# Second attention: the last two key tiles' probabilities weighted in full float32, one matmul each

### Which function is being tuned?

```python
def _L1_attn_ref(x, w_qkv, w_out):                # 16 heads of 16, causal
    ...
    scores = jnp.einsum('bqhd,bkhd->bhqk', q, k)
    scores = jnp.where(causal_mask[None, None], scores, NEG)
    attn = jax.nn.softmax(scores, axis=-1)
    out = jnp.einsum('bhqk,bkhd->bqhd', attn, v).reshape(b, s, HIDDEN)
    return out @ w_out
```

### Which lines change?

For key tiles 2 and 3 the transposed bank is copied whole, as float32, into a tile of its own. VectorE makes no low part of it, and TensorE does one float32 matmul per key tile, with `both_parts` read as float32, in place of two fp32r matmuls. Waits on VectorE's third split are replaced by waits on ScalarE's copy (`turn_whole`); the counts of the other two are renumbered. Key tiles 0 and 1 are as before.

```diff
-        pT = [m.pair(f"pT{i}", [P, CAUSAL]) for i in range(2)]
+        pT = [m.pair(f"pT{i}", [P, KEY_AT[2]]) for i in range(2)]
+        whole_pT = [m.sb(f"whole_pT{i}", [P, CAUSAL - KEY_AT[2]]) for i in range(2)]
...
+        WHOLE = TURN_TILES[2]
...
             def weigh(w, k):
                 at = w // GROUP * GROUP * GAP + w % GROUP * BT * P + k * P
-                high, low = both(pT[w % 2], slice(None), slice(KEY_AT[k], KEY_AT[k] + (BT - k) * P))
+                keys = slice(KEY_AT[k], KEY_AT[k] + (BT - k) * P)
+                if k in WHOLE:
+                    keys = slice(keys.start - KEY_AT[2], keys.stop - KEY_AT[2])
+                    return pe.matmul(out_bank[:, k * P:], f32(both_parts[:, at:at + P]), whole_pT[w % 2][:, keys], start=False,
+                                     stop=w % GROUP == GROUP - 1 and k == BT - 1)
+                high, low = both(pT[w % 2], slice(None), keys)
...
-                        pe.wait_ge(turn_read, 3 * g + bank + 1)
+                        if bank < 2:
+                            pe.wait_ge(turn_read, 2 * g + bank + 1)
+                        else:
+                            pe.wait_ge(turn_whole, g + 1)
...
-                pe.wait_ge(turn_read, 3 * g + 3)
+                pe.wait_ge(turn_read, 2 * g + 2)
+                pe.wait_ge(turn_whole, g + 1)
...
-                act.copy(pT[v % 2][0][:, at:at + width], turn_bank[group][:, 0:width]).then_inc(turn_high, 1)
+                if group == 2:
+                    act.copy(whole_pT[v % 2][:, :], turn_bank[group][:, 0:width]).then_inc(turn_whole, 1)
+                else:
+                    act.copy(pT[v % 2][0][:, at:at + width], turn_bank[group][:, 0:width]).then_inc(turn_high, 1)
...
-                dve.wait_ge(turn_high, 3 * (HALF * s + v) + group + 1)
+                dve.wait_ge(turn_high, 2 * (HALF * s + v) + group + 1)
...
-                if turning:
-                    turned(s, v, 2)
```

More of the change, by code:

```diff
@@ L1565, in attention1_phase @@
         exp_done, inverse_ready, probs_ready = m.sem("exp_done"), m.sem("inverse_ready"), m.sem("probs_ready")
-        turn_ready, turn_high, turn_read = m.sem("turn_ready"), m.sem("turn_high"), m.sem("turn_read")
+        turn_ready, turn_high, turn_read, turn_whole = m.sem("turn_ready"), m.sem("turn_high"), m.sem("turn_read"), m.sem("turn_whole")
         weighed = m.sem("weighed")
@@ L1864, in _ @@
             for bank in range(3):
-                turned(0, 0, bank)
+                if bank < 2:
+                    turned(0, 0, bank)
                 peak_of(0, LEAD - 1, bank)
```

### What did one profiled run look like?

How to read it: one execution, slowest core, us unless ns; L and a number is a source line. 1 busy time by engine, 2 the same in 40 slices (tenths; PEclk the granted TensorE clock), 3 DMA queues, 4 the chain that set the end, 5 groups by cost and what they waited for, 6 DMA issues and landing times. The chain is left out here.

```text
span 1558.0 us, 28759 instructions
## 1 busy us (share of the span) xinstructions
PE 1263.6 (81%) x8658; PEld 1104.9 (71%) x8659; DVE 1048.4 (67%) x2721; ACT 882.9 (57%) x2306; POOL 561.6 (36%) x814
## 2 busy tenths in 40 slices
PE   4799999999999999999528863868888886518993
PEld 3798989899998989998416752747666765307882
DVE  6576767767676767777565436578888886595444
ACT  5455656556565656555525544577777785435551
POOL 4122322323132322322026750264545552055772
PEclk9899999999999999999758995979999999558996
DMA  4000000000000000000232343655544400822335
GB/s 132 1 21 1 21 2 20 0 20 0 0 20 0 20 0 20 0 1 1 75 101 75 101 134 89 196 88 67 65 63 63 54 0 1 257 37 72 102 103 192
DMA packets 73275, 86.39 MB, mean 55 GB/s; under 512 B 6992, under 2 KB 65792, under 8 KB 73216
## 3 DMA queue, kind: packets, MB, share of 16 engines
q1 hardware_dynamic: 64000, 60.49, 16.8%
q0 software_dynamic: 9216, 25.18, 5.2%
HBM read 61.52 MB, written 24.12 MB: 55 GB/s over the span
## 5 line engine op out<-in xcount | busy, mean ns | idle before, releaser
L452 POOL TENSOR_TENSOR l0a_probs<-l0a_probs,a_inverse 128x128 f32<-128x128 f32 x64 | 25.7, 402 | 512.8 <-DVE a_inverse L759 512.8
L661 ACT ACTIVATE l0a_probs<-a_score,a_shift 128x128 f32<-128x128 f32 (+3 forms) x256 | 134.2, 527 | 70.1 <-DVE a_shift L754 64.3
L1725 ACT ACTIVATE a_probs<-a_score,a_shift 128x128 f32<-128x128 f32 (+3 forms) x256 | 134.7, 535 | 26.3 <-DVE a_shift L1797 25.2
L1814 DVE TENSOR_TENSOR a_pT_lo<-a_turn,a_pT_hi 128x384 fp32r<-128x384 f32 (+1 forms) x192 | 113.7, 594 | 46.0 <-ACT a_pT_hi L1736 46.0
L749 DVE CUSTOM_DVE_ANT_0 a_score<-a_score,l0c_causal_row 128x128 f32<-128x128 f32 (+3 forms) x256 | 123.3, 502 | 4.2 <-PE a_score L51 1.6
L767 DVE TENSOR_TENSOR a_pT_lo<-a_turn,a_pT_hi 128x384 fp32r<-128x384 f32 (+1 forms) x192 | 114.8, 599 | 13.7 <-ACT a_pT_hi L671 12.1
L671 ACT CAST a_pT_hi<-a_turn 128x384 fp32r<-128x384 f32 (+1 forms) x192 | 97.3, 511 | 42.1 <-PE a_turn L542 41.2
L1736 ACT CAST a_pT_hi<-a_turn 128x384 fp32r<-128x384 f32 (+1 forms) x192 | 93.4, 530 | 37.2 <-PE a_turn L1641 37.2
L1797 DVE TENSOR_REDUCE a_shift<-a_score 128x1 f32<-128x128 f32 (+3 forms) x256 | 111.6, 477 | 4.3 <-PE a_score L1633 4.3
L1607 POOL TENSOR_SCALAR a_probs<-a_probs,a_inverse 128x256 f32<-128x256 f32 (+2 forms) x192 | 110.2, 592 | 0.0
L454 POOL TENSOR_SCALAR l0a_probs<-l0a_probs,a_inverse 128x256 f32<-128x256 f32 (+2 forms) x192 | 109.8, 590 | 0.0
(11 more groups left out here) (369 smaller groups left out, 4602.7 us busy)
## 6 DMA issues: line engine op xcount, KB each, us to landing
l_qs<-qk_parts SPq DMA_DIRECT2D x56, 128.0 KB, 4.5
l_ks<-qk_parts SPq DMA_DIRECT2D x56, 128.0 KB, 8.1
qk_parts<-p_parts SPq DMA_DIRECT2D x16, 384.0 KB, 2.7
l1f_up_lo<-in_L_ffn_w_dram SPq DMA_DIRECT2D x4, 1408.0 KB, 12.3
token_rows<-ln_xn SPq DMA_DIRECT2D x8, 512.0 KB, 2.8
l0me_picked<-choice_outs SPq DMA_DIRECT2D x8, 512.0 KB, 7.4
l1f_up_lo<-choice_outs SPq DMA_DIRECT2D x8, 512.0 KB, 7.4
all_x<-in_L_attn_x_dram SPq DMA_DIRECT2D x4, 512.0 KB, 5.7
```

Of the source, the lines that this page charges most:

```text
L661: last = act.activation(probs[u % 2][:, TRI[i]:TRI[i] + (i + 1) * P], score_bank[bank][:, col:col + (i + 1) * P], ACT.Exp, bias=shift[:, u ...
L1725: last = act.activation(probs[u % 4][:, TRI[i]:TRI[i] + (i + 1) * P], score_bank[bank][:, col:col + (i + 1) * P], ACT.Exp, bias=shift[:, u ...
L1814: dve.tensor_tensor(pT[v % 2][1][:, at:at + width], turn_bank[group][:, 0:width], f32(pT[v % 2][0][:, at:at + width]), ALU.subtract).then_ ...
```

### How long did it take before?

| what | value |
|---|---|
| time, median of 3 runs | 1560.69 us (1559.98 to 1562.33) |
| the profiled execution, its own time | 1559.74 us |
| its span in the profile | 1558.0 us |
| busy over the whole span | PE 81%, PEld 71%, DVE 67%, ACT 57%, POOL 36% |
| busy in the 30 us from 1150 us on, inside the second attention | PE 25.04, PEld 20.19, DVE 26.47, ACT 24.36, POOL 15.76 us |
| granted TensorE clock in that stretch | 1.00 |

### What was predicted before the run?

The prediction took the ring of TensorE's weighing and transposes, ScalarE's copy and last exponentials as the bound, VectorE's relief as worth next to nothing; 64 x 6/8 x 0.27 = 13 us more, likeliest 1574 us, 1564 to 1585 us.

### What happened to the run time?

The edit cost 0.52% of the run time.

The changed kernel takes 1568.53 us (median of 5 runs, 1566.51 to 1570.92) against 1560.16 us for the kernel before in as many runs (1558.85 to 1562.33): 8.4 us more, a ratio of 1.0052, 95% interval 1.0036 to 1.0067. The profiled execution took 1568.53 us, its span is 1566.8 us.

What follows compares the result with a forecast made beforehand.

Steps and rivals of the forecast that it cites:

- The relief of VectorE is worth nothing: VectorE's dropped 0.55 us split stands before a split already waiting 0.22 us for ScalarE's copy; saving worth next to nothing.
- What weighing gains in length goes into the slot: TensorE's weighing precedes the transposes ScalarE copies, without VectorE's slack; about 0.3 us more should lengthen the slot.
- The price of a float32 matmul, four fp32r passes: Key tiles 2 and 3 on TensorE: 4 x 0.12 plus 4 x 0.06, 0.72 us instead of 0.41 us.
- some hundredths of slack: Slack deducted from the 0.3 us added per slot before it reaches the ring, leaving 0.27 us.
- The number of slots that feel it: Six of eight slots lengthen; the two after VectorE places values do not, as ScalarE then waits for VectorE.
- The 15 waits of ScalarE for the transposes: In slots with a projection ScalarE sits idle for TensorE's bank 0 transposes, 20.9 us in 15 waits.
- The sum: Added time over the 64 slots, six of eight growing by 0.27 us: 13 us.
- The strongest way to the other side: Float32 matmul costs 0.115 us per 128 columns, pair 0.35 us, kernel 1557 us; faster given 0.06.

### Why was the prediction right in direction and too high in size?

The kernel became slower, by 8.4 us (1560.16 to 1568.53 us, ratio 1.0052, interval 1.0036 to 1.0067); 1574 us was forecast, with a range of 1564 to 1585 us. The main cause is that the two float32 matmuls of a slot take 0.65 us where the four fp32r matmuls took 0.41 us, and that they stand in a ring: ScalarE's last exponentials of a slot free a score bank, TensorE fills it, weighs, and does four transposes, ScalarE copies these and only then takes the next last exponentials. A slot is one head, and eight make a pass. In five slots of eight this ring is the one that ends last, and each of them became 0.23 us longer, which makes 8.6 us over the 64 heads.

- **The relief of VectorE is worth nothing: right.** The forecast said that VectorE's next split waits for ScalarE's copy anyway. With the relief alone, TensorE's work kept, the kernel took 1558.3 us beside 1559.3 us (ratio 0.9992, interval 0.9972 to 1.0011), and the 64 heads of the phase 281.93 us against 281.96 us; VectorE's wait for that copy grew from 46.0 to 76.8 us instead. The forecast found 42 such waits in some 50 slots; a slot lasts 4.5 us on average, not 3.6, so 190 us hold 42 slots, and the wait is there in each.
- **What weighing gains in length goes into the slot: right.** With 0.24 us of fp32r matmuls added to the old kernel and nothing else changed, it took 1568.5 us, as much as with the change, and the same five slots grew. With the float32 matmuls moved behind the transposes, the same matmuls gave 1549.4 us, and the phase took 272.1 us in place of 290.6 us.
- **The price of a float32 matmul, four fp32r passes: right in kind, too dear.** The forecast took the spacing of the fp32r matmuls, 0.12 us for 256 columns, times four, and 0.72 us for the two key tiles. Measured are 0.65 us: 0.21 us for each of the two records of a 256-column matmul, and the remaining 0.22 us for the 128-column one. The added time is 0.24 us a slot, where the forecast had 0.3 and, less some hundredths of slack, put 0.27 into the sum. The slack was not there, as 0.23 of the 0.24 us arrived. The 0.04 us that the forecast saw between the end of the transposes and ScalarE's copy (1137.51 and 1137.55) are there in the changed kernel too (1141.71 and 1141.75), where the copy is shown waiting for them: they are the hand-over. The copy of the kernel before was even a little late, as the two of the five slots that have neither a projection nor an output gave back 0.05 and 0.06 us when one fp32r matmul for each key tile took the place of two.
- **The number of slots that feel it: one too many.** The forecast took out the two slots that follow VectorE's placing of values. These did not grow, but nor did the one after the second projection, in which ScalarE waits 0.65 us for VectorE, busy with adding the projected rows. Five slots of eight, not six. The 15 waits of ScalarE for the transposes that the forecast put down to the slots with a projection belong to three slots of a pass: the two with a projection (2.23 and 1.22 us) and the one in which an output is copied out (0.72 us).
- **The sum:** 64 x 6/8 x 0.27 = 13 us was forecast. Measured from the instruction of VectorE that opens a slot to the one that opens the next, there are 63 intervals. The first three, which fill the pipeline, hardly grew (3.03, 3.04, 9.16 us before, 3.02, 3.03, 9.19 us after); of the other 60, 39 grew, by 0.20 to 0.24 us each, and the phase by 8.6 us.
- **The strongest way to the other side, a float32 matmul as cheap as a float32 transpose: did not happen.** Four transposes of 128 columns start about 0.11 us apart ((0.60 - 0.27) / 3), and the float32 matmul of 128 columns takes 0.22 us, twice that.

The trace's two records of the 256-column matmul, in two narrow looks at the changed kernel, start 0.21 us apart:

```profile
1140.46 0.38 PE L1653 MATMUL a_out<-a_whole_pT,a_both_parts 128*128 128x256 f32 x1
```

```profile
1140.67 0.38 PE L1653 MATMUL a_out<-a_whole_pT,a_both_parts 128*128 128x256 f32 x1
```

The granted clock in this stretch is 1.00 in both kernels, the 2.4 GHz level. The Trainium skill, "FP8 and Floating Point Precision", section "TensorE Precision Notes", states that a true FP32 matmul makes four passes through the array, the high and low halves of both operands with each other. The trace agrees as far as it can show it: two records a matmul, 0.43 us in all for 256 columns, some 3.6 times the 0.12 us of one fp32r matmul of that width.

Why three slots did not grow shows in ScalarE's waits. In the slot after the second projection of the changed kernel ScalarE waits for VectorE, and then finds its transposes ready:

```profile
1156.64 0.37 ACT L1736 ACTIVATE a_probs<-a_score,a_shift 128x128 f32<-128x128 f32 x1 [0.65 <-DVE a_shift L1811]
...
1157.18 0.60 PE L1643 MATMUL a_turn<-all_ident,a_probs 128*128 128x128 f32 x4
...
1158.01 0.59 ACT L1750 CAST a_pT_hi<-a_turn 128x512 fp32r<-128x512 f32 x1
```

The transposes are done at 1157.78, 0.23 us before the copy at 1158.01; the added time has gone into this slack. In the kernel before the transposes were done at 1152.92, 0.45 us ahead of the same copy at 1153.37:

```profile
1152.30 0.62 PE L1641 MATMUL a_turn<-all_ident,a_probs 128*128 128x128 f32 x4
...
1153.37 0.60 ACT L1736 CAST a_pT_hi<-a_turn 128x512 fp32r<-128x512 f32 x1
```

### What carries over to other kernels?

Where several engines are 80 to 90% busy, trade work between them only after finding, slot by slot, which hand-over ends last: 0.55 us taken from VectorE brought nothing here, 0.24 us added to TensorE cost nearly all of itself in five slots of eight. One float32 matmul in place of two fp32r ones is the longer way for TensorE (0.65 against 0.41 us for 256 and 128 columns together), a loss where it stands in the chain that ends last. Moving work behind the operation that others wait for did more than the exchange of matmuls: 18 us less in the phase than with the float32 matmuls ahead of the transposes, 10 us less than the kernel before. Whether the fp32r matmuls would do as well in that place was not measured. Gains and losses are not symmetric near a tie: 0.24 us more a slot cost 8.6 us in the phase, 0.23 us less a slot, with one fp32r matmul in place of two, gave back 5.6 us.

### What was not expected of the hardware?

A true float32 matmul shows as two records in the trace, so equal counts of records (8658 before and after) do not mean equal numbers of matmuls: 128 fewer were issued. A float32 transpose leaves one record and takes half of the time of a float32 matmul of the same shape (0.11 against 0.22 us for 128 columns).
